# Local attention: mask added on VectorE together with the maximum of each head, exponentials read from SBUF

## What was changed

The matmuls that put the mask into PSUM are gone, and the first score matmul of each bank starts it anew. VectorE now does one tensor_tensor_reduce per head (8 per tile in place of 2 reductions): it adds the bf16 mask to the scores, writes the negated sum to the SBUF buffer of the probabilities, and accumulates the minimum, which is the negated maximum. ScalarE waits for each head on its own and takes the exponential in place in SBUF with scale -1. The two halves are heads 0 to 3 and 4 to 7 in place of even and odd ones, and the twelve transposes of the probabilities go by pairs of heads, so that all three banks complete with the last pair.

```diff
@@ -314,6 +314,9 @@
         def scores_of(h):
             o = (place(h) // 2) * CH + (place(h) % 2) * KEYS
             return PS[:, o:o + KEYS]
+
+        def prob(h):
+            return pr[:, h // 2, (h % 2) * KEYS:(h % 2 + 1) * KEYS]
 
         def keys_of(row, odd):
 
@@ -814,12 +817,12 @@
                     act.wait_ge(qkT_ps, t + (START + 1))
                     A.copy(kT[:, u, :, WIN:KEYS], bank(7).rearrange("p (a b) -> p a b", a=H // 2)).then_inc(kT_ready, 1)
 
-                def exps(t, j):
-
-                    act.wait_ge(max_ready, 2 * t + (START + j + 1))
-                    for h in range(j, H, 2):
-                        ins = A.activation(pr[:, h // 2, j * KEYS:(j + 1) * KEYS], scores_of(h), ACT.Exp,
-                                           bias=nmx[:, place(h):place(h) + 1], accum_out=rsum[:, place(h):place(h) + 1])
+                def exps(t, half):
+
+                    for h in range(4 * half, 4 * half + 4):
+                        act.wait_ge(max_ready, H * t + (START + h + 1))
+                        ins = A.activation(prob(h), prob(h), ACT.Exp, scale=-1.0,
+                                           bias=nmx[:, h:h + 1], accum_out=rsum[:, h:h + 1])
                     ins.then_inc(p_ready, 1)
 
                 def copy_pT(t):
@@ -1162,38 +1165,30 @@
                             ins = nc.tensor.transpose(bank(b)[:, g * P:(g + 1) * P], ra[:, o:o + P], ident[:, :])
                         ins.then_inc(done, 1)
 
-                def masks(t, m):
-
+                def scores(t, u):
                     pe.wait_ge(pT_ready, t + START)
                     pe.wait_ge(pTo_ready, t + START)
                     pe.wait_ge(pTw_ready, t + START)
-                    for j in range(2):
-                        if j:
-                            pe.wait_ge(qT_ready, t + (START + 1))
-                        for b in range(2 * j, 2 * j + 2):
-                            add(bank(b, 2 * KEYS).rearrange("p (e k) -> p e k", e=2), ident_bf[:, :],
-                                keys_of(m, j).unsqueeze(1).to_broadcast([P, 2, KEYS]), start=True)
-
-                def scores(t, u):
                     pe.wait_ge(qT_ready, t + (START + 1))
                     pe.wait_ge(kT_ready, t + (START + 1))
                     pe.wait_ge(kw_ready, t + START)
                     for h in range(H):
                         j = h % 2
                         rows = slice(DH * j, DH * j + DH)
-                        ins = add(scores_of(h), qT[rows, h // 2, :], keys_of(kT[rows, u, h // 2, :], j))
-                        if h >= H - 2:
+                        ins = add(scores_of(h), qT[rows, h // 2, :], keys_of(kT[rows, u, h // 2, :], j), start=(place(h) % 2 == 0))
+                        if h % 4 == 3:
                             ins.then_inc(sim2_ps, 1)
 
                 def turn_p(t):
 
-                    for j in range(3):
-                        if j < 2:
-                            pe.wait_ge(pn_ready, 2 * t + (START + j + 1))
-                        for g in range(H // 2):
-                            o = (0, TILE + 2 * WIN, TILE)[j]
-                            ins = nc.tensor.transpose(bank(j)[:, g * P:(g + 1) * P], pr[:, g, o:o + P], ident[:, :])
-                        ins.then_inc(pT_ps, 1)
+                    for half in range(2):
+                        pe.wait_ge(pn_ready, 2 * t + (START + half + 1))
+                        for g in range(2 * half, 2 * half + 2):
+                            for j in range(3):
+                                o = (0, TILE + 2 * WIN, TILE)[j]
+                                ins = nc.tensor.transpose(bank(j)[:, g * P:(g + 1) * P], pr[:, g, o:o + P], ident[:, :])
+                                if g == H // 2 - 1:
+                                    ins.then_inc(pT_ps, 1)
 
                 def weigh_v(t, u):
 
@@ -1228,7 +1223,6 @@
                     pe.wait_ge(za_done, START + NC * l)
                 project_qk(base + 1, 1)
                 turn_qk(base)
-                masks(base, mask0_bf)
                 scores(base, 0)
                 project_v(base, 0)
                 project_qk(base + 2, 0)
@@ -1248,7 +1242,6 @@
                         mean_squares(5 + l, range(0, 2))
                     if left >= 1:
                         turn_qk(t + 1)
-                        masks(t + 1, mask_bf)
                         scores(t + 1, 1 - u)
                     weigh_v(t, u)
                     if left >= 1:
@@ -1617,27 +1610,27 @@
                     dve.wait_ge(qT_ps, t + (START + 1))
                     V.tensor_copy(qT[:, :, :], bank(3).rearrange("p (a b) -> p a b", a=H // 2)).then_inc(qT_ready, 1)
 
-                def maxima(t, j):
-                    dve.wait_ge(sim2_ps, 2 * t + (START + j + 1))
-                    s = PS[:, 2 * j * CH:(2 * j + 2) * CH].rearrange("p (b c) -> p b c", c=CH)[:, :, 0:2 * KEYS]
-                    V.tensor_reduce(nmx[:, 4 * j:4 * j + 4].rearrange("p (b e) -> p b e", e=2),
-                                    s.rearrange("p b (e k) -> p b e k", k=KEYS), AX_X, ALU.max,
-                                    negate=True).then_inc(max_ready, 1)
+                def maxima(t, half, m):
+                    dve.wait_ge(sim2_ps, 2 * t + (START + half + 1))
+                    plain(dve)
+                    for h in range(4 * half, 4 * half + 4):
+                        V.tensor_tensor_reduce(out=prob(h), in0=scores_of(h), in1=keys_of(m, h % 2), scale=-1.0,
+                                               scalar=-LOWEST, op0=ALU.add, op1=ALU.min,
+                                               accum_out=nmx[:, h:h + 1]).then_inc(max_ready, 1)
 
                 def copy_pT(t):
 
                     dve.wait_ge(pT_ps, 3 * t + (START + 2))
                     V.tensor_copy(pT[:, H // 2:H, :], bank(1).rearrange("p (a b) -> p a b", b=TILE)).then_inc(pTo_ready, 1)
 
-                def inverses(t, j):
-                    dve.wait_ge(p_ready, 2 * t + (START + j + 1))
-                    V.reciprocal(rinv[:, 4 * j:4 * j + 4], rsum[:, 4 * j:4 * j + 4]).then_inc(rinv_ready, 1)
-
-                def normalise(t, j):
-                    dve.wait_ge(rinv_ready, 2 * t + (START + j + 1))
-                    for h in range(j, H, 2):
-                        p_h = pr[:, h // 2, j * KEYS:(j + 1) * KEYS]
-                        ins = V.tensor_scalar(p_h, p_h, rinv[:, place(h):place(h) + 1], None, ALU.mult)
+                def inverses(t, half):
+                    dve.wait_ge(p_ready, 2 * t + (START + half + 1))
+                    V.reciprocal(rinv[:, 4 * half:4 * half + 4], rsum[:, 4 * half:4 * half + 4]).then_inc(rinv_ready, 1)
+
+                def normalise(t, half):
+                    dve.wait_ge(rinv_ready, 2 * t + (START + half + 1))
+                    for h in range(4 * half, 4 * half + 4):
+                        ins = V.tensor_scalar(prob(h), prob(h), rinv[:, h:h + 1], None, ALU.mult)
                     ins.then_inc(pn_ready, 1)
 
                 def residual(t, off):
@@ -1651,8 +1644,8 @@
                 scale_q(base)
                 copy_qT(base)
                 rotate(base + 1, 1, (0,))
-                maxima(base, 0)
-                maxima(base, 1)
+                maxima(base, 0, mask0_bf)
+                maxima(base, 1, mask0_bf)
                 rotate(base + 1, 1, (1,))
                 inverses(base, 0)
                 sum_squares(base + 1)
@@ -1672,8 +1665,8 @@
                     if left >= 2:
                         rotate(t + 2, t + (2 - base))
                     if left >= 1:
-                        maxima(t + 1, 0)
-                        maxima(t + 1, 1)
+                        maxima(t + 1, 0, mask_bf)
+                        maxima(t + 1, 1, mask_bf)
                     if left >= 2:
                         add_parts(t + 2)
                         sum_squares(t + 2)
```

## What the kernel has to compute

```python
def local_attention(q, k, v):
    b, h, n, d = q.shape
    w = n // WINDOW                       # WINDOW = 64
    bq = q.reshape(b, h, w, WINDOW, d) * QK_SCALE
    ...
    bk, bv = (look_around(bk), look_around(bv))   # window before, own window
    ...
    sim = jnp.einsum('bhwid,bhwjd->bhwij', bq, bk)
    i = bt[:, :, None]
    j = btk[:, None, :]
    mask = (i < j) | (i > j + WINDOW) | (j == -1)
    sim = jnp.where(mask, -jnp.finfo(sim.dtype).max, sim)
    attn = jax.nn.softmax(sim, axis=-1)
    out = jnp.einsum('bhwij,bhwjd->bhwid', attn, bv)
    return out.reshape(b, h, n, d)

def _layer(x, wqkv, qs, ksc, wo, lg, lb, w1, b1, w2, b2):
    h = shift_token(x)
    q, k, v = jnp.split(h @ wqkv, 3, axis=-1)
    ...
    q = l2norm(q) * qs
    k = l2norm(k) * ksc
    q, k = rotary_xpos(q, k)
    o = local_attention(q, k, v)
    x = x + o @ wo
    ...                                   # layer norm, gated MLP, residual
```

## Baseline

| what | value |
| --- | --- |
| time, median of 3 runs | 998.01 us (993.82 to 998.97) |
| profiled execution | 998.5 us, span 996.7 us |
| busy share of the span | PE 83%, VectorE (DVE) 76%, ScalarE (ACT) 60%, GpSimd (POOL) 49% |
| chain that ended last, by engine | PE 37%, DVE 25%, ACT 20%, issue 14% |
| one tile of attention in the steady state (from one copy of L1630 to the next, 601.00 to 611.92 us) | 10.92 us |
| granted TensorE clock, 560 to 680 us | 1.00 of full speed |
| span in which the 256 exponentials of L821 start | 526.2 to 934.8 us, with the first layer's MLP in the middle |

### One profiled run, no edit

The page is one execution under the profiler, slowest core; times in us unless marked ns, Lnnn a source line. Parts: engine busy times, 40 slices in busy tenths (PEclk is TensorE's granted clock), DMA queues, the critical chain, the costliest instruction groups (busy, mean ns, idle before and its releaser), DMA issues.

```text
span 996.7 us, 17642 instructions
## 1 busy us (share of the span) xinstructions
PE 822.9 (83%) x5004; PEld 530.4 (53%) x5004; DVE 755.4 (76%) x2830; ACT 600.3 (60%) x1515; POOL 486.2 (49%) x375
## 2 busy tenths in 40 slices
PE   5667778787787877767868999998986999999987
PEld 3524455555554545446625666666433766666633
DVE  1938899999999999722258999998236899999523
ACT  3665545455554555426576788777634777877652
POOL 4003677767777776853024555553034455555100
PEclk9677999999999999987998999999988999999989
DMA  6600000000000000000000000000000000000001
GB/s 216 186 0 0 1 2 1 0 1 0 0 0 0 0 0 0 1 1 0 1 0 1 1 0 0 0 0 1 0 1 0 2 0 0 0 0 1 1 1 42
DMA packets 17692, 11.55 MB, mean 12 GB/s; under 512 B 6083, under 2 KB 16749, under 8 KB 17517
## 3 DMA queue, kind: packets, MB, share of 16 engines
q1 hardware_dynamic: 15932, 11.02, 3.5%
q10 hardware_dynamic: 1712, 0.01, 0.1%
HBM read 9.98 MB, written 1.05 MB: 11 GB/s over the span
## 4 chain that ended last, share of the span: by engine, by line
PE 37%; DVE 25%; ACT 20%; issue 14%; POOL 1%; DVEq 1%; DMA 1%; SPq 0%; ACTq 0%; POOLq 0%
PE PS L915 26%; DVE arena L1497 12%; ACT arena L821 8%; PE PS L1195 4%; ACT arena L684 4%; PE PS L919 4%; DVE nmx L1623 3%; DVE arena L1591 2%; PE PS L1162 2%; DVE cand L1479 2%; ACT arena L834 1%; ACT rstd L577 1%; DVE PS L1483 1%; ACT rstd L580 1%; DVE arena L1593 1%
## 5 line engine op out<-in xcount | busy, mean ns | idle before, releaser
L684 ACT COPY arena<-PS 128x512 f32<-128x512 f32 x256 | 131.8, 599 | 143.3 <-PE PS L915 143.3
L438 POOL TENSOR_TENSOR arena<-arena 128x1024 f32<-128x1024 f32 x64 | 151.0, 2359 | 113.1 <-DVE arena L1497 113.1
L915 PE MATMUL PS<-ZA,ZB 64*128 64x512 f32 x512 | 132.9, 635 | 80.1 <-DVE arena L1497 54.6
L1497 DVE SCALAR_TENSOR_TENSOR arena<-PS,thr,arena 128x1024 f32<-128x1024 f32 x128 | 158.5, 1279 | 26.5 <-ACT arena L684 23.7
L821 ACT ACTIVATE arena<-PS,nmx 128x192 f32<-128x192 f32 x256 | 103.7, 431 | 35.0 <-DVE nmx L1623 35.0
L915 PEld LDWEIGHTS PS<-ZA,ZB 64*128 64x128 f32 x512 | 51.1, 192 | 121.4 <-issue 121.4
L495 POOL TENSOR_TENSOR arena<-arena 128x512 f32<-128x512 f32 x64 | 64.6, 1010 | 100.2 <-ACT arena L798 97.4
L501 POOL TENSOR_TENSOR arena<-arena,rr 128x512 f32<-128x512 f32 x32 | 52.4, 1638 | 87.7 <-ACT rr L811 87.7
L438 POOL TENSOR_TENSOR rotL<-arena 128x1024 f32<-128x1024 f32 x32 | 75.4, 2357 | 2.8
L915 PE MATMUL PS<-wqkv_s,hc 128*128 128x512 f32 (+1 forms) x160 | 67.7, 536 | 8.5 <-ACT arena L798 3.2
L1640 DVE TENSOR_SCALAR arena<-arena,rinv 128x192 f32<-128x192 f32 x256 | 68.0, 329 | 1.1
(11 more groups left out here) (205 smaller groups left out, 1938.8 us busy)
## 6 DMA issues: line engine op xcount, KB each, us to landing
rot_s<-in_rotary SPq DMA_DIRECT2D x1, 2048.0 KB
wqkv_s<-in_L_ffn_wqkv SPq DMA_DIRECT2D x1, 1536.0 KB
x_tok<-in_L_attn_x SPq DMA_DIRECT2D x4, 256.0 KB, 4.3
rotL<-in_L_ffn_wq SPq DMA_DIRECT2D x1, 1024.0 KB, 7.6
out<-x_tok SPq DMA_DIRECT2D x4, 256.0 KB, 2.3
wmod_s<-in_L_wmod SPq DMA_DIRECT2D x2, 384.0 KB, 5.5
w_s<-in_L_ffn_w SPq DMA_DIRECT2D x1, 682.0 KB
arena<-in_L_ffn_expert_down SPq DMA_DIRECT2D x1, 512.0 KB, 9.4
```

The source lines that it names most:

```text
L438: nc.gpsimd.tensor_tensor(out, a, b, ALU.add).then_inc(added_ready, 1)
L684: A.copy(head_s[2 * p + j][:, n * CH:(n + 1) * CH], bank(2 * j + n)).then_inc(pair_ready, 1)
L915: return nc.tensor.matmul(o, w, m, start=start, stop=stop)
L1497: V.scalar_tensor_tensor(out=head_s[h], in0=PS[:, 2 * j * CH:2 * (j + 1) * CH], scalar=thr[:, u, h:h + 1], in1=head_s[h], op0=ALU.is_ge, o ...
```

## Measured

Change in run time: +0.84%.

The changed kernel takes 1004.6 us (median of 8 runs, 1000.28 to 1008.29) against 995.89 us for the kernel before on the same chips (8 runs, 993.82 to 998.97). The ratio is 1.0084, 95% interval 1.0053 to 1.0115: slower by 0.84%, 8.7 us.

The account below looks back on a forecast made before the run. The prediction took VectorE to bound the attention loop: 0.1 us growth from the maxima, against 0.31 us of idle time gone, net about -0.2 us a tile, -6 us over some 30 tiles, giving 992 us, range 984 to 1018 us.

Parts of the forecast that it names:

- The forecast's sum for a tile: Steady attention tile: loop grows 0.1 us from the exchange on VectorE, about 0.31 us of idle time goes.
- VectorE bounds the attention loop: Attention loop: VectorE idles only about 0.13 and 0.18 us a tile before two copies; removing mask matmuls alone pays nothing.
- A head's maximum costs 0.37 us, eight of them 1.2 us more than the two reductions: VectorE's maxima: about 0.37 us a head with accumulator read, eight 3.0 us against 1.81 us, 1.2 us more.
- The addition behind the maxima absorbs the delay, as it waits for GpSimd anyway: VectorE's add_parts, 1.67 us, waits for GpSimd's addition, so about 1.1 us of delay only turns waiting into work.
- ScalarE is done 0.4 us earlier and VectorE's idle time goes: ScalarE starts after the first head, ends some 0.4 us earlier; VectorE's 0.31 us idle before two copies should go.
- The side named as the strongest risk: VectorE's maxima: at 0.45 us or more a head, +12 us over 30 tiles, 1010 us; slower by over 0.5%: 0.37.
- The transposes by pairs of heads cost up to 0.4 us, covered by the earlier start: At the first copy of the probabilities, transposes by pairs cost up to 0.4 us, which ScalarE's earlier start covers.
- The forecast's net, 0.2 us a tile saved: Attention loop: about -0.2 us for each of some 30 steady tiles, -6 us in all.

## Review

### Why the prediction was wrong

The forecast was 992 us, in a range of 984 to 1018 us, faster with a chance of 0.45; the kernel became slower, 1004.6 us against 995.89 us. The time lies in the range, but only by luck, as the forecast's reasons for a slower kernel did not come about; the direction is missed.

**The main cause.** In each steady tile VectorE scales the second group of four heads by their inverse sums while GpSimd scales k by its inverse norms (scale_k). With the two side by side the four scalings took 1.79 us instead of 1.01 us, and the stretch to the next operation 1.72 us instead of 0.92 us. Nearly all of it falls on one scaling, which started 0.20 us after scale_k and took 1.10 us instead of 0.32 us; before, the last of the four had started 0.13 us ahead of scale_k. That 0.80 us a tile is more than all that the change gains elsewhere (0.37 us), and turns a tile of 10.91 us into one of 11.35 us. With scale_k held back until the scaling was done, and everything else of the change kept, the kernel took 984.5 us, 1.1% less than before (ratio 0.9889, interval 0.9860 to 0.9918). And in the kernel before, ScalarE's inverse norms moved forward by one copy were enough to bring the 1.79 us about and to make it 1012.1 us (ratio 1.0168, interval 1.0137 to 1.0199).

**The step that failed.** The forecast's sum for a tile kept the second scaling at its old price: it put the effect of an earlier ScalarE on GpSimd, and through GpSimd on VectorE, at nothing, and gave no reason. That term measured 0.80 us a tile.

**VectorE bounds the attention loop.** Right. The loss of 0.43 us a tile can be read from VectorE's list alone. In the steady tiles VectorE waited for scores in neither kernel, so the freed TensorE (30 us less busy) had nothing to give there directly; the mask matmuls were not taken out alone.

**A head's maximum costs 0.37 us, eight of them 1.2 us more than the two reductions.** Right in kind, too high in size. The operation and its accumulator read (a small instruction that writes out the running minimum) take 0.28 us from start to start (603.15 to 603.43 us), eight 2.22 us, only 0.49 us more than the 1.73 us that the two reductions take from start to start (the 1.81 us of the forecast is their duration, up to the end of the last). The forecast added 0.10 us for the read to the operation's own time of about 0.25 us and took 0.37 us for both; in fact the read takes 0.08 us and the next head's operation starts at the same time as the read. From 560 to 690 us the trace has 88 operations of 350 ns and 88 reads of 82 ns.

**The addition behind the maxima absorbs the delay, as it waits for GpSimd anyway.** Right. That addition, of the rotated parts of q on VectorE, fell from 1656 to 1175 ns, and it takes 3.32 us together with the maxima in both kernels. In the steady tiles of both it ended 0.54 to 0.56 us after GpSimd's addition of the parts of k, although in the tiles shown it had started 0.15 us behind that addition's start before and 0.65 us behind it after.

**ScalarE is done 0.4 us earlier and VectorE's idle time goes.** Right in itself, a little smaller in size, and this is where the failed step begins. ScalarE's first exponential starts 0.39 us after the maxima begin, and not 0.99 us; it ran 0.44 us a head against 0.40 us before, so its list comes 0.33 us earlier against VectorE's (the inverse norms' last operation starts 5.10 us after the maxima begin, and not 5.43 us). VectorE's idle time before the copies of the transposed probabilities and of q fell from 0.32 to 0.06 us a tile. But the same list holds the inverse norms, which release GpSimd's scale_k. That moved from 0.82 to 0.50 us after the start of the second group's scaling, from its end into its middle. The forecast followed ScalarE's gain only into the output projection and the transposes, and never asked which GpSimd work it also starts sooner, although it had just used a wait of VectorE for GpSimd, in the addition behind the maxima.

**The side named as the strongest risk was another one.** The forecast priced a maximum of 0.45 us or more a head, which would have cost 12 us. The operation measured 0.28 us, so this did not happen. That the kernel still came out slower, by 8.7 us, has a cause that stood in no sentence of the forecast.

**The transposes by pairs of heads cost up to 0.4 us, covered by the earlier start.** The forecast's net, 0.2 us a tile saved, is what the kernel with scale_k held back shows: 10.69 us a tile against 10.91 us, with 0.17 us of VectorE's idle time a tile left before the copy, nearly all of it waiting for these transposes (2.1 us over 12 tiles). Before the maxima it waited for the scores once in that stretch, for 1.94 us, in the layer's last tile. From the first to the last copy of the probabilities its two layers take 162.1 us each against 166.0 and 165.9 us, 7.6 us less together, more than 26 steady intervals give (5.7 us), mostly because the interval between the first two copies of a layer is 10.8 us there and 12.1 us in the kernel before. Where the other 3 us of its measured 10.6 us come from was not followed. Whether the transposes by pairs are better or worse than by banks was not run alone.

**What stays open.** The changed kernel's eight times fall into two sets, 1000.3 to 1002.0 us and 1007.2 to 1008.3 us. The four of the first set had a granted TensorE clock of 0.959 to 0.966 over the whole execution, the four of the second one of 0.950 to 0.952. The trace is of one in the first set, so where the 6 us or so between the sets arise, whether the lower clock is their cause, and why it was granted, stays open. The median of 1004.6 us lies between the two sets.

### To carry to other kernels

When a change lets one engine finish earlier, list everything that this engine releases, and look for what each released instruction will run beside, not only for what it lets end sooner. VectorE and GpSimd were the pair to look at here: of two instructions that work from SBUF, either GpSimd's took about 0.5 us longer (1.69 us against 1.18 us) or VectorE's 0.8 us (1.10 us against 0.32 us), and a shift of 0.3 us decided which. If they meet, a wait that orders them can be worth more than the change itself: one line took this kernel from 1004.6 to 984.5 us. The same line brought nothing that can be measured clearly in the kernel before (992.7 us against 995.1 us, interval of the ratio 0.996 to 1.000), where the two hardly met. And a delay that comes from reordering is fragile: with the inverse norms moved behind two copies of ScalarE the changed kernel took 991.6 us, because VectorE then waited for them too, and because those copies are missing in the last tiles of a layer, where the two met again.

### What the runs showed of the hardware

- Four tensor_scalar of 128x192 float32 in SBUF on VectorE, one behind the other, took 1.01 us by themselves and 1.79 us with a GpSimd tensor_tensor of 1.18 us started in their middle. The loss is that of one instruction: the last one took 1.10 us instead of 0.32 us and ended 0.12 us after GpSimd's. GpSimd's had started 0.50 us after the first of the row, 0.20 us before the last. In the kernel before with the inverse norms taken earlier, GpSimd's came 0.32 us after the first of the four; there the third took 1.10 us, and it too ended 0.12 us after GpSimd's. GpSimd's instruction took 1.12 us in the mean from 560 to 690 us there, and 1.18 us in the changed kernel, its shortest means of all runs.
- The other way round GpSimd loses: where VectorE's scale_q (128x512, both inputs in SBUF) started 0.10 us after scale_k, in the kernel before, scale_k took 1.69 us, and where it started 0.16 us ahead of it, with scale_k held back in the changed kernel, 1.42 us; scale_q stayed at 0.69 us in both. So in these meetings one of the two takes nearly all of the loss: the scaling with 1.10 us instead of 0.32 us beside a scale_k of 1.12 to 1.18 us, or scale_k with 1.42 to 1.69 us beside a scale_q of 0.69 us. Why it is the one or the other was not shown.
- The new operation, with the scores in PSUM and only the mask in SBUF, did not take longer beside GpSimd. In the tile shown GpSimd worked beside nearly all eight (its addition of 1.27 us from 604.45 us on, other additions before), and each took 0.34 to 0.35 us. Over both layers all 256 took 0.34 to 0.36 us, among them 24 with no GpSimd instruction beside them, at 0.35 to 0.36 us.
- Reading the exponentials' input from SBUF instead of PSUM brought ScalarE nothing: 441 ns for an exponential of 128x192 against 431 ns, and 0.44 us a head against 0.40 us from start to start, with the read of its sum.
